# Layer norm's scale and shift: from VectorE to one activation on ScalarE

## The edit

VectorE's second instruction of each layer norm is taken out. GpSimd, after the power, multiplies the mean by the power and by -1 into a new small tile, and ScalarE computes the normalised tile in one activation with a scale and a bias per row. The semaphore of the normalised tile is now given by ScalarE. All five lists of steps are ordered anew: ScalarE's has the sixteen `ln.i.t.1` and `lnF.i.t.1` steps, VectorE's no longer has them, and TensorE's has 95 warming matmuls for 94. The gate product (`u` on GpSimd) stays as it was.

```diff
@@ GpSimd
                 elif kind in ("ln", "lnF") and step[3] == 0:
                     w, t = int(kind == "lnF"), step[2]
                     pool.wait_ge(*at("momentsF" if w else "moments", step))
-                    pool.tensor_tensor(ln_rs[w][:, t:t + 1], ln_ve[w][:, t:t + 1], neg_half[:, :], ALU.pow)\
+                    pc.link(pool.tensor_tensor(ln_rs[w][:, t:t + 1], ln_ve[w][:, t:t + 1], neg_half[:, :], ALU.pow))
+                    pool.tensor_scalar(ln_shift[w][:, t:t + 1], ln_mv[w][:, t, 0:1], ln_rs[w][:, t:t + 1], -1.0, ALU.mult, ALU.mult)\
                         .then_inc(sems["rstdF" if w else "rstd"], 1)
@@ ScalarE
+                elif kind == "ln":
+                    t = step[2]
+                    act.wait_ge(*at("rstd", ("ln", i, t, 0)))
+                    act.wait_ge(*at("xT_ps", ("tp", i - 1, t)))
+                    act.activation(xh[:, t, :], xres[half][:, t, :], ACT.Identity, scale=ln_rs[0][:, t:t + 1],
+                                   bias=ln_shift[0][:, t:t + 1]).then_inc(sems["xh_ready"], 1)
+                elif kind == "lnF":
+                    t = step[2]
+                    act.wait_ge(*at("rstdF", ("lnF", i, t, 0)))
+                    act.wait_ge(*at("xTF_ps", ("tpF", i - 1, t)))
+                    act.wait_ge(*at("xT_split", ("tp", 1, T - 1)))
+                    act.activation(xhF[:, t, :], xres[ffn(i)[1]][:, t, :], ACT.Identity, scale=ln_rs[1][:, t:t + 1],
+                                   bias=ln_shift[1][:, t:t + 1]).then_inc(sems["xhF_ready"], 1)
@@ VectorE
-            def normalised(w, t, dst, src):
-
-                return dve.tensor_scalar(dst[:, t, :], src[:, t, :], ln_mv[w][:, t, 0:1], ln_rs[w][:, t:t + 1], ALU.subtract,
-                                         ALU.mult)
...
-                elif kind == "ln":
-                    t = step[2]
-                    dve.wait_ge(*at("rstd", ("ln", i, t, 0)))
-
-                    dve.wait_ge(*at("xT_ps", ("tp", i - 1, t)))
-                    normalised(0, t, xh, xres[side]).then_inc(sems["xh_ready"], 1)
```

More of the change, by code:

```diff
@@ L132 @@
     "PE": """
[L133 to L157, removed]
+warm.13@0 tp.0.0@3 tp.0.1@4 warm.11@0 qk.0.0@3 qk.0.1@1 v.0@6 warm.6@0 tp.1.1@6 tp.1.0@1 warm.4@0 max.0.0.0@2
@@ new lines @@
+max.0.0.1@5 warm.2@0 wt.0.0@2 wt.0.1@0 negmax.0.0@6 max.0.1.0@3 max.0.1.1@4 qk.1.0@1 qk.1.1@0 negmax.0.1@7
+max.0.2.0@2 max.0.2.1@5 exp.0.0.0@3 exp.0.0.1@2 warm.1@7 negmax.0.2@7 max.0.3.0@5 max.0.3.1@1 exp.0.1.0@3 pv.0.0.0@6
+pv.0.0.1 negmax.0.3@7 wt.1.0@5 wt.1.1@1 out.0.0@4 max.1.0.0@6 max.1.0.1@2 max.1.0.2@4 max.1.0.3@6 exp.0.1.1@1
+exp.0.2.0@2 exp.0.2.1@0 pv.0.1.0@4 negmax.1.0@5 max.1.1.0@6 pv.0.1.1 max.1.1.1@1 max.1.1.2@3 out.0.1@5 exp.0.3.0@6
+max.1.1.3@1 wt.2.0@0 wt.2.1@3 exp.0.3.1@5 pv.0.2.0@6 pv.0.2.1 negmax.1.1@4 max.1.2.0@0 exp.1.0.0@2 out.0.2@4
@@ new lines @@
+max.1.2.1@6 warm.1@5 max.1.2.2@3 pv.0.3.0@2 pv.0.3.1 max.1.2.3@0 out.0.3@6 exp.1.0.1@4 exp.1.0.2@2 v.1@7
+negmax.1.2@1 exp.1.0.3@5 wt.3.0@2 wt.3.1@0 max.1.3.0@6 max.1.3.1@3 max.1.3.2@1 pv.1.0.0@0 pv.1.0.1 pv.1.0.2 pv.1.0.3
+exp.1.1.0@6 exp.1.1.1@3 out.1.0@2 max.1.3.3@0 exp.1.1.2@5 exp.1.1.3@7 exp.1.2.0@2 pv.1.1.0@0 pv.1.1.1 pv.1.1.2
+pv.1.1.3 tpF.1.0@4 negmax.1.3@5 out.1.1@2 exp.1.2.1@6 exp.1.2.2@0 exp.1.2.3@3 u.1.0@4 exp.1.3.0@1 exp.1.3.1@6
+pv.1.2.0@3 pv.1.2.1 pv.1.2.2 pv.1.2.3 u.1.1@0 out.1.2@2 exp.1.3.2@6 exp.1.3.3@3 pv.1.3.0@1 pv.1.3.1 pv.1.3.2
@@ new lines @@
+pv.1.3.3 warm.2@4 out.1.3@4 tpF.1.1@0 wt.4.0@3 wt.4.1@1 warm.1@5 u.1.2@5 u.1.3@2 warm.14@7 hT.1.0@5 wt.5.0@7
+wt.5.1@3 warm.12@4 dn.1.0@1 hT.1.1@2 tpF.2.0@6 warm.4@4 dn.1.1 u.2.0@4 hT.1.2@1 u.2.1@2 dn.1.2@1 hT.1.3@6 tp.2.0@7
+warm.1@0 tpF.2.1@5 warm.1@0 dn.1.3 u.2.2@3 u.2.3@5 tp.2.1@4 hT.2.0@2 warm.7@0 dn.2.0@5 qk.2.0@1 warm.3@0 hT.2.1@4
+qk.2.1@0 dn.2.1 v.2@3 hT.2.2@0 max.2.0.0@4 max.2.0.1@1 dn.2.2@7 hT.2.3@0 negmax.2.0@2 max.2.1.0@5 max.2.1.1@3 dn.2.3
+tp.3.0@2 negmax.2.1@4 max.2.2.0@0 max.2.2.1@6 exp.2.0.0@4 exp.2.0.1@0 tp.3.1@3 negmax.2.2@6 max.2.3.0@4 max.2.3.1@0
@@ new lines @@
+qk.3.0@2 qk.3.1@6 exp.2.1.0@4 negmax.2.3@2 exp.2.1.1@0 pv.2.0.0@7 pv.2.0.1 exp.2.2.0@5 exp.2.2.1@2 out.2.0@4
+pv.2.1.0@0 max.3.0.0@5 max.3.0.1@2 pv.2.1.1 exp.2.3.0@6 out.2.1@1 negmax.3.0@0 max.3.1.0@4 max.3.1.1@6 pv.2.2.0@0
+pv.2.2.1 exp.2.3.1@4 out.2.2@3 negmax.3.1@7 max.3.2.0@0 max.3.2.1@4 pv.2.3.0@3 pv.2.3.1 exp.3.0.0@1 exp.3.0.1@5
+exp.3.1.0@3 out.2.3@0 exp.3.1.1@5 tpO.2.0@4 tpO.2.1@1 negmax.3.2@0 max.3.3.0@2 max.3.3.1@5 v.3@7 wo.2.0@0 wo.2.1@6
+negmax.3.3@3 pv.3.0.1@2 pv.3.0.2 pv.3.0.3 exp.3.2.0@0 out.3.0@2 exp.3.2.1@6 pv.3.1.1@5 pv.3.1.2 pv.3.1.3 exp.3.3.0@2
@@ L158 @@
+tpF.3.1@1 out.3.1@6 tpF.3.0@0 pv.3.2.1@7 pv.3.2.2 pv.3.2.3 exp.3.3.1@4 out.3.2@1 c.3.0@3 pv.3.3.1@4 pv.3.3.2
+pv.3.3.3 c.3.1@6 out.3.3@7 c.3.2@3 tpO.3.0@2 tpO.3.1@4 c.3.3@7 warm.2@0 wo.3.0@5 wo.3.1@2 dc.3.0@3 dc.3.1 c.3.4@7
+c.3.5@2 dc.3.2 dc.3.3 warm.2@0 tpF.4.0@1 tpF.4.1@4 dc.3.4 dc.3.5 warm.1@0 c.4.0@2 c.4.1@3 c.4.2@0 warm.4@6 c.4.3@7
+c.4.4@2 dc.4.0@3 c.4.5@4 dc.4.1 dc.4.2 dc.4.3 warm.2@6 dc.4.4 warm.1@6 dc.4.5
 """,
     "ACT": """
-w0.0 w0.1 tp.0.0 tp.0.1 qk.0.0 qk.0.1 wq.0.2 qpad.1.0 kpad.1.0 v.0 tp.1.0 tp.1.1 negmax.0.0 wt.0.0 wt.0.1 qk.1.0
@@ L161 @@
[L161 to L170, removed]
@@ L171 @@
-c.3.0 c.3.1 h1.3.0 pv.3.3.3 h1.3.1 c.3.2 tpO.3.0 tpO.3.1 c.3.3 h1.3.2 h1.3.3 c.3.4 c.3.5 h1.3.4 h1.3.5 tpF.4.1
-tpF.4.0 c.4.0 c.4.1 h1.4.0 c.4.2 h1.4.1 h1.4.2 c.4.3 c.4.4 h1.4.3 c.4.5 h1.4.4 h1.4.5
+w0.0 ln.0.0.1 ln.0.1.1 w0.1 tp.0.0 tp.0.1 qk.0.0 qk.0.1 wq.0.2 v.0 ln.1.0.1 ln.1.1.1 tp.1.1 tp.1.0 qpad.1.0 wt.0.0
+wt.0.1 negmax.0.0 wq.1.2 kpad.1.0 negmax.0.1 wload.2 qk.1.0 qk.1.1 exp.0.0.0 exp.0.0.1 negmax.0.2 qpad.1.1 exp.0.1.0
+pv.0.0.1 negmax.0.3 bload.0 wt.1.0 wt.1.1 kpad.1.1 wq.2.2 exp.0.1.1 exp.0.2.0 wload.3 pv.0.1.1 negmax.1.0 bsplit.0
@@ new lines @@
+bload.1 exp.0.2.1 exp.0.3.0 wt.2.0 wt.2.1 pv.0.2.1 negmax.1.1 exp.0.3.1 exp.1.0.0 wload.4 wq.3.2 pv.0.3.1 exp.1.0.1
+exp.1.0.2 negmax.1.2 v.1 wt.3.0 wt.3.1 exp.1.0.3 lnF.1.0.1 wload.5 bsplit.1 pv.1.0.3 exp.1.1.0 exp.1.1.1 exp.1.1.2
+exp.1.1.3 exp.1.2.0 pv.1.1.3 tpF.1.0 negmax.1.3 lnF.1.1.1 wq.4.2 exp.1.2.1 exp.1.2.2 wq.5.2 exp.1.2.3 exp.1.3.0
+exp.1.3.1 u.1.0 pv.1.2.3 biases.0 u.1.1 exp.1.3.2 exp.1.3.3 pv.1.3.3 tpF.1.1 wt.4.0 wt.4.1 u.1.2 lnF.2.0.1 u.1.3
+wt.5.0 hT.1.0 lnF.2.1.1 wt.5.1 hT.1.1 tpF.2.0 hT.1.2 u.2.0 u.2.1 ln.2.0.1 hT.1.3 tp.2.0 tpF.2.1 u.2.2 ln.2.1.1 u.2.3
@@ new lines @@
+tp.2.1 hT.2.0 qk.2.0 hT.2.1 qk.2.1 hT.2.2 hT.2.3 ln.3.0.1 negmax.2.0 tp.3.0 negmax.2.1 ln.3.1.1 exp.2.0.0 exp.2.0.1
+tp.3.1 negmax.2.2 qk.3.0 qk.3.1 exp.2.1.0 exp.2.1.1 negmax.2.3 pv.2.0.1 exp.2.2.0 exp.2.2.1 pv.2.1.1 exp.2.3.0
+negmax.3.0 pv.2.2.1 exp.2.3.1 negmax.3.1 pv.2.3.1 exp.3.0.0 exp.3.0.1 exp.3.1.0 exp.3.1.1 tpO.2.0 negmax.3.2 tpO.2.1
+pv.3.0.3 negmax.3.3 lnF.3.1.1 exp.3.2.0 exp.3.2.1 pv.3.1.3 lnF.3.0.1 tpF.3.1 tpF.3.0 exp.3.3.0 pv.3.2.3 exp.3.3.1
+c.3.0 pv.3.3.3 h1.3.0 c.3.1 c.3.2 tpO.3.0 tpO.3.1 h1.3.1 h1.3.2 c.3.3 h1.3.3 c.3.4 c.3.5 lnF.4.0.1 h1.3.4 lnF.4.1.1
@@ L173 @@
+h1.3.5 tpF.4.0 tpF.4.1 c.4.0 c.4.1 h1.4.0 c.4.2 h1.4.1 h1.4.2 c.4.3 c.4.4 h1.4.3 c.4.5 h1.4.4 h1.4.5
 """,
     "DVE": """
[L175 to L188, removed]
@@ L189 @@
-lnF.4.0.1 h1.3.4 h1.3.5 tpF.4.1 tpF.4.0 dc.3.5 c.4.0 c.4.1 c.4.2 c.4.3 c.4.4 c.4.5 dc.4.5
+kpad.0.0 vpad.0 ln.0.0.0 ln.0.1.0 kpad.0.1 w0.0 tp.0.0 tp.0.1 w0.1 tp.0.0 tp.0.1 wq.0.0 ln.1.1.0 ln.1.0.0 qk.0.0
+wq.1.0 qk.0.1 wq.0.3 max.0.0.0 max.0.0.1 max.0.1.0 max.0.1.1 wq.1.3 max.0.2.0 max.0.2.1 qk.1.0 qk.1.1 max.0.3.0
+max.0.3.1 wq.2.0 out.0.0 max.1.0.0 max.1.0.1 max.1.0.2 max.1.0.3 wq.2.3 max.1.1.0 max.1.1.1 max.1.1.2 out.0.1
+max.1.1.3 wq.3.0 max.1.2.0 out.0.2 max.1.2.1 max.1.2.2 wq.3.3 out.0.3 max.1.2.3 lnF.1.0.0 wq.4.0 max.1.3.0 max.1.3.1
@@ new lines @@
+max.1.3.2 xq.1.0.0 lnF.1.1.0 out.1.0 max.1.3.3 xq.1.0.2 wq.5.0 tpF.1.0 out.1.1 xq.1.1.0 wq.4.3 wq.5.3 xq.1.1.2 u.1.0
+out.1.2 u.1.1 hq.1.0.0 hq.1.1.0 out.1.3 tpF.1.1 lnF.2.0.0 lnF.2.1.0 hq.1.0.2 u.1.2 xq.2.0.0 hq.1.1.2 u.1.3 hq.1.2.0
+xq.2.0.2 hT.1.0 xq.2.1.0 hq.1.3.0 hT.1.1 tpF.2.0 hq.1.2.2 dn.1.1 ln.2.0.0 hq.1.3.2 hT.1.2 xq.2.1.2 u.2.0 u.2.1
+hT.1.3 tp.2.0 tpF.2.1 hq.2.0.0 dn.1.3 ln.2.1.0 hq.2.0.2 u.2.2 hq.2.1.0 u.2.3 tp.2.1 hT.2.0 hq.2.2.0 hq.2.1.2
+hq.2.3.0 qk.2.0 hT.2.1 hq.2.2.2 qk.2.1 dn.2.1 hq.2.3.2 hT.2.2 max.2.0.0 max.2.0.1 v.2 ln.3.0.0 hT.2.3 max.2.1.0
@@ new lines @@
+max.2.1.1 dn.2.3 ln.3.1.0 max.2.2.0 max.2.2.1 tp.3.0 tp.3.1 max.2.3.0 max.2.3.1 qk.3.0 qk.3.1 out.2.0 max.3.0.0
+max.3.0.1 out.2.1 max.3.1.0 max.3.1.1 out.2.2 max.3.2.0 max.3.2.1 out.2.3 tpO.2.0 tpO.2.1 max.3.3.0 max.3.3.1 v.3
+wo.2.0 wo.2.1 lnF.3.0.0 lnF.3.1.0 out.3.0 out.3.1 tpF.3.1 tpF.3.0 out.3.2 c.3.0 h1.3.0 out.3.3 c.3.1 c.3.2 tpO.3.0
+h1.3.1 tpO.3.1 c.3.3 wo.3.0 wo.3.1 lnF.4.0.0 h1.3.2 h1.3.3 lnF.4.1.0 c.3.4 c.3.5 h1.3.4 h1.3.5 tpF.4.0 tpF.4.1
+dc.3.5 c.4.0 c.4.1 c.4.2 c.4.3 c.4.4 c.4.5 dc.4.5
@@ L190 @@
 """,
     "Pool": """
[L192 to L196, removed]
```

24 lines of the change are left out of this document (12 added, 12 removed).

## The program it belongs to

```python
def _layernorm(x, axis=-1, eps=1e-05):
    m = jnp.mean(x, axis=axis, keepdims=True)
    v = jnp.var(x, axis=axis, keepdims=True)
    return (x - m) / jnp.sqrt(v + eps)
...
x = L0_attn_x
x = x + _L0_attn_ref(_layernorm(x, axis=-1), gamma, beta, w_qkv)       # causal, 16 heads of 16
x = x + _L0_ffn_ref(_layernorm(x, axis=-1), w_gate, w_up, w_down)      # 4-bit block quantised, silu gate
x = x + _L1_attn_ref(_layernorm(x, axis=-1), Wq, bq, Wk, bk, Wv, bv, Wo, bo)   # window of 64
x = x + _L1_ffn_ref(_layernorm(x, axis=-1), w_gate, w_up, w_down)      # 8-bit integer weights, silu gate
```

## Where the time went without the edit

| | before |
|---|---|
| time, median of 3 runs | 197.26 us (197.1 to 197.55) |
| the profiled execution's own time | 197.48 us |
| its span on the slowest core | 195.4 us |
| TensorE busy | 181.8 us (93%), 1524 matmuls |
| VectorE busy | 162.2 us (83%), 341 instructions |
| ScalarE busy | 103.5 us (53%), 198 instructions |
| GpSimd busy | 99.7 us (51%), 142 instructions |
| chain that ended last | TensorE 64%, VectorE 27%, issue 5%, ScalarE 1%, GpSimd 1% |

### Profiler output for the unedited kernel

One profiled execution on the slowest core, in us unless ns is written; L12 is line 12 of the kernel. 1 busy time (PEld: TensorE's weight loads), 2 busy tenths in 40 slices (PEclk: granted clock), 3 DMA queues, 4 the chain that ended last, 5 costly groups with the idle time before them and its releaser, 6 DMA issues.

```text
span 195.4 us, 4306 instructions; the slowest of 8 cores (194.8 to 195.4 us)
## 1 busy us (share of the span) xinstructions
PE 181.8 (93%) x1524; PEld 145.3 (74%) x1524; DVE 162.2 (83%) x341; ACT 103.5 (53%) x198; POOL 99.7 (51%) x142
## 2 busy tenths in 40 slices
...
GB/s 146 265 19 158 165 67 207 197 76 140 78 1 0 77 1 3 243 79 0 5 2 0 54 3 184 139 4 1 81 133 116 6 1 95 70 5 0 54 0 54
DMA packets 11860, 14.30 MB, mean 73 GB/s; under 512 B 1280, under 2 KB 10688, under 8 KB 11840
## 3 DMA queue, kind: packets, MB, share of 16 engines
...
## 4 chain that ended last, share of the span: by engine, by line
PE 64%; DVE 27%; issue 5%; ACT 1%; POOL 1%; DVEq 0%; ACTq 0%
PE ps L757 7%; DVE negm L1270 6%; PE ps L946 6%; PE ps L793 6%; PE ps L991 5%; PE ps L975 4%; PE ps L899 4%; PE ps L874 4%; PE ps L808 3%; PE ps L826 3%; PE ps L834 3%; DVE work L558 3%; PE ps L870 3%; PE ps L829 3%; DVE q_neg L547 2%
## 5 line engine op out<-in xcount | busy, mean ns | idle before, releaser
L1270 DVE TENSOR_REDUCE negm<-ps 128x4 f32<-128x768 f32 (+4 forms) x40 | 38.9, 1001 | 1.7 <-PE ps L839 0.9
L1082 ACT ACTIVATE work<-ps 128x1024 f32<-128x1024 f32 (+3 forms) x40 | 32.0, 827 | 10.4 <-PE ps L874 7.3
L681 POOL TENSOR_TENSOR ln_rs<-ln_ve,neg_half 128x1 f32<-128x1 f32 x16 | 10.3, 644 | 46.7 <-DVE ln_ve L1176 46.6
L757 PE MATMUL ps<-identb 128*128 128x512 bf16 x94 | 26.1, 407 | 2.2 <-POOLq L636 2.2
L568 POOL TENSOR_TENSOR work<-work,q_scale 128x768 f32<-128x768 f32 (+4 forms) x18 | 17.7, 986 | 18.1 <-DVE work L559 17.5
L1014 ACT ACTIVATE work<-ps 128x256 f32<-128x256 f32 (+3 forms) x38 | 16.3, 435 | 9.9 <-PE ps L899 6.3
L554 POOL TENSOR_TENSOR work<-work,q_inv 128x768 f32<-128x768 f32 (+4 forms) x18 | 17.5, 970 | 0.0
L757 PEld LDWEIGHTS ps<-identb 128*128 128x128 bf16 x94 | 9.1, 103 | 11.2 <-issue 2.2
L899 PE MATMUL ps<-work 128*32 128x256 f32 (+3 forms) x352 | 17.4, 321 | 0.0
L826 PE MATMUL ps<-rows 127*128 127x128 f32 (+3 forms) x64 | 15.7, 355 | 1.0 <-DVE negm L1270 0.7
L865 PE MATMUL ps<-rows 128*128 128x256 f32 (+1 forms) x96 | 15.9, 296 | 0.1
...
## 6 DMA issues: line engine op xcount, KB each, us to landing
...
```

The costliest lines, as they stand in the source:

```text
L757: pe.matmul(ps[:, bank, :], identb[:, :], repeated(identb, 4), start=True, stop=True, skip_group_check=True)
L1082: act.activation(dst, head_columns(s, n, heads)[:, :, skip:n], ACT.Exp, scale=HD ** -0.5)\
L1270: dve.tensor_reduce(dst, src, AX_X, ALU.max, negate=True).then_inc(sems["max_done"], 1)
```

## Expected

The prediction took VectorE to bound the kernel from about 40 to 100 us. Relief of 3.3 us less 1.2 us for longer exposed norms gave about 2.1 us, hence 195.2 us, between 193.3 and 197.6.

## On the chip

New time over old: 1.0244, so slower.

The kernel after takes 202.19 us (median of four runs, 201.89 to 202.37) against 197.35 us for the kernel before on the same chip: 4.84 us slower, a ratio of 1.0244 with an interval of 1.0225 to 1.0264. The forecast was 195.2 us. The profiled execution took 202.37 us.

A forecast was written before the change was run, and what follows sets the result against it.

The forecast's parts named there:

- VectorE is the bound from 40 to 100 us.: From about 40 to 100 us the other engines wait for VectorE, busy 18.91, 19.00 and 19.00 us per 20.
- the 0.81 us ahead of the norm at 63.47 us: One normalisation stands in the chain of waits itself at 63.47 us, after 0.81 us of waiting.
- Eight normalisations of 0.41 us lie in the bound stretch: 3.3 us back.: Three feed-forward norms and third attention norm, where VectorE bounds or just ahead: 8 x 0.41 gives 3.3 us.
- ScalarE needs about the same for one.: A normalisation's latency hardly changes on ScalarE: half-width affine activation 450 ns, copy of 128x256 384, VectorE 408.
- The shift takes 0.3 us, exposed four times: 1.2 us.: GpSimd's linked multiply lengthens exposed norms, twice at the start, near 132 and 179 us: about 1.2 us together.
- The new order gives or takes some tenths.: Across the kernel, the new order of the steps may take or add some tenths of the 2.1 us gain.
- The strongest other side: ScalarE reaches the first feed-forward norms late, 198.2 us.: At 60 to 80 us ScalarE runs late behind exponentials; quantisation slips 2 us, kernel takes 198.2; slower given 0.19.

## Review

### Why the prediction was wrong

The forecast was 195.2 us, faster by 2.1; measured were 202.19, slower by 4.84.

**The main cause.** The move gave nothing back, and the new lists that came with it brought stalls, which make up most of the 4.84 us. In the profiled execution of the kernel after, the slowest core took 200.6 us and a core that the stalls hardly hit 195.8; in the kernel before all cores took 194.8 to 195.4.

**First, the move wins nothing.** The two engines that took the normalisations over become what VectorE waits for. With only the six normalisations of 63 to 112 us moved and everything else as before, the kernel took 199.37 us for 197.35: 2.0 us slower, where six times 0.41 had been counted as won. On one core followed through, 0.6 us of this stood from 70 us on, and 0.7 us came between 129 and 150 us, with a transfer of query and key rows in the chain. VectorE's busy time from 80 to 100 us fell from 18.96 to 17.30 us, and the freed 1.66 us came back as one wait of 1.70 us for GpSimd. In the kernel after, VectorE waits 3.0 us for the two helpers between 60 and 112 us, before 0.5. And in the kernel after with one 512 KB load issued earlier, two cores had neither a stretched instruction nor a transfer in their chain of waits: they took 195.7 and 195.8 us, 0.5 and 0.9 us longer than before, where 2.1 us less had been forecast. Whether this rest is the longer norm or the new order, no run separates.

**Second, stalls in the new lists.** One holds a shift on GpSimd (the small multiply that forms the bias of ScalarE's activation) at 2.1 to 3.1 us instead of 0.27 at the start, on six cores; the other is a 4 KB transfer of row maxima, issued together with a 512 KB load, that stands for 3.8 to 5.3 us in the chain of six cores. The slowest core, which had both, was 4.7 us behind the one that they hardly hit by 72 us. With a wait that orders the shifts ahead of VectorE's first split of the weights, and the load issued some 25 to 30 us earlier, both were gone, and the kernel took 200.01 us, 2.7 above before. That the two changes gave back only 2.1 us has a reason in the trace: seven cores then had a transfer of query and key rows in their chain at 32 or 44 us, and the slowest lost clock at 65 to 75 us. With all sixteen normalisations moved but the lists of before, the kernel took 203.0 us, 5.5 above before; so the old order, with the places that the new steps got in it, suits the move no better. How the 4.84 us split exactly into move, order and stalls, no run shows.

Step by step:

- *"VectorE is the bound from 40 to 100 us."* It was the busiest small engine, but a busy share of 95% in a stretch is not yet a promise that each piece taken off it shortens the end. At 92 us GpSimd's list was the next limit: it ran with one gap of 0.44 us from 88.3 to 95.7 us, though it was busy only 13.15 of the 20 us around it. The average of the window hid this. And the 0.81 us ahead of the norm at 63.47 us, read as waiting, were VectorE's own work: an instruction of 0.96 us that began at 62.59.
- *"Eight normalisations of 0.41 us lie in the bound stretch: 3.3 us back."* This step failed: nothing came back. Only four start between 40 and 100 us and two more at 105 and 111, and the next reader of a normalised feed-forward tile is VectorE's quantiser. As long as the norm stood on VectorE, its result needed no handover; moved, it became a round trip through GpSimd and ScalarE. With the six moved, the first product of the feed-forward stage began 0.32 to 0.58 us later, not earlier.
- *"ScalarE needs about the same for one."* Missed by half: 0.59 to 0.60 us against 0.41. The two rows that sized it were an affine activation of 128 columns (0.45 us) and a plain copy of 256 from PSUM (0.38 us); neither has this width with both a scale and a bias per row. The Trainium skill, "ScalarE: Activation LUTs", section "What ACT_TABLE_LOAD costs", prices an activation with immediate scale and bias at 186 ns plus 0.833 ns per element and adds about 93 ns for each operand given per row; an estimate by that for 256 elements is 585 ns. The trace agrees: 585 to 605.
- *"The shift takes 0.3 us, exposed four times: 1.2 us."* The size was right (median 0.27 us), the count was not: the shift also costs where GpSimd's list is full, two of them 0.70 us ahead of two other products at 91 us, and at the start it was held for up to 3.08 us.
- *"The new order gives or takes some tenths."* This step failed too, and by more: the two stalls of the new order put the slowest core 4.7 us behind an undisturbed one, and removing them gave back 2.1 us of time.
- *"The strongest other side: ScalarE reaches the first feed-forward norms late, 198.2 us."* The right place and half of the mechanism. With the six moved, VectorE waited 0.41 us for ScalarE there and its quantiser began 0.05 to 0.34 us late, not 2; the stalls of the new lists and GpSimd's full list were not seen.

The stall of the start, in one sentence: VectorE's split of the weights, which reads two tiles in SBUF, keeps GpSimd off from the moment its own wait (for ScalarE's rounding of the weights) is met, although a memset of 1.76 us still stands ahead of it. Of 16 starts without the extra wait (eight cores in two kernels), ten had a stretched shift or a stretched power, the instruction ahead of a shift, and all ten had the weights rounded by 7.53 us; the six whose rounding ended at 7.58 us or later had none. In 16 starts with the wait there was none, though on eight of them the weights were rounded by 7.21 us, and the memset ran there too. The Trainium skill, "SBUF — State Buffer", section "SBUF: two separate sides", says that GpSimd and a VectorE operation with two SBUF inputs take a shared pair of ports exclusively, whichever starts first holding it for its whole instruction. The trace agrees that the shift ended only with the split (9.70 and 9.58 us); but the shift here was held although it started at 6.62 and the split ran only from 8.68, so by the measurement the queued operation counted already.

What stays open: why the 4 KB transfer takes up to 5.3 us beside the load (that eight cores load in step was only thought of), why transfers of query and key rows then stand in the chain at 32 or 44 us, why with six norms moved another 0.7 us is lost between 129 and 150 us, and whether a better place for these six in the lists would cost less.
